# A graph layer with a routed feed-forward layer: gathering five chunks of every block's edge list while the edges are still being sorted, and the rest with the node stage

## What was changed

The chunks of a block are split: 5 chunks (`C1`) are gathered in a first pass, 13 (`C2`) in a second. After 16 pieces (`PA`) the five first chunks of each block are read from the table and turned into lists; a block that has fewer entries by then continues at entry 640 (`jump_made`), so that whatever comes later goes to the other 13 chunks. Pieces 17 to 51 are then sorted while 490 chunks (98 x 5) are gathered, picked and summed: the orders on DVE, PE, ACT and POOL are interleaved by a fixed plan (`picks_by`, `place_turn`, `count_turn`, `append_turn`), with about 12.6 chunks to a piece for 440 chunks, and 50 chunks after the last piece. The sums of the first pass go by ACT to SBUF and by SP to DRAM (`part_dram`). The second pass is the node stage with 13 chunks a block; it loads a block's partial sum, adds it, multiplies by -(diag + 1) on DVE (before, POOL did this scaling in the sort stage), and goes on as before. In PSUM, ranking and placing have one pair of banks each in place of two pairs, since the sums of the gathers and the lists need the others. The gathers in sum are still 1,764.

```diff
+    PA, C1 = 16, 5
+    C2 = CH - C1
+    NP1 = NT * C1
+    BACK = NPC - PA - 1
+    PEND = NP1 - 50
+    LEAD = 8
...
+        def picks_by(h):
+            return (h + 1) * PEND // (2 * BACK)
+        def place_turn(q, g):
+            return max(0, picks_by(2 * (q - PA)) - LEAD) + 3 * g if q < NPC - 1 else PEND - LEAD + 3 * g
+        def count_turn(q, g):
+            return max(0, picks_by(2 * (q - PA - 2)) - LEAD) + 6 + 3 * g
+        def append_turn(q):
+            return picks_by(2 * (q - PA + 1) + 1) + 6 if q < NPC - 2 else PEND + 14 + 8 * (q - NPC + 2)
+        LIST_TURN = PEND + 30
...
 # SP
-            sp.wait_ge(app, 16 * NGRP)
-            sp.dma_start(tabs[0:NT, :, :], tab_rows[:, 0:CAP, :]).then_inc(tab_in, 16)
+            sp.wait_ge(app, 16 * 2 * PA)
+            sp.dma_start(tabs[0:NT, 0:C1 * P, :], tab_rows[:, 0:C1 * P, :]).then_inc(tab_in, 16)
+            for t in range(NT):
+                if t == LIST_TURN // C1 - 1:
+                    sp.wait_ge(app, 16 * NGRP)
+                    sp.wait_ge(list_used, 1)
+                    sp.dma_start(tabs[0:NT, :, :], tab_rows[:, C1 * P:CAP, :]).then_inc(tab_in, 16)
+                part_store(t)
...
+                sp.dma_start(part_in[:, t % XR, :], part_dram[t * P:(t + 1) * P, :]).then_inc(x_got[t % XR], 16)
...
 # POOL
-            for q in range(NPC):
+            for q in range(PA):
                 for g in range(2):
                     append(q, g)
-                if q < NG:
-                    ln_scale(q)
+            for b in range(LNB):
+                pool.wait_ge(ln_out[b], 16 * len(range(b, NG, LNB)))
+            pool.wait_ge(list_used, 1)
+            for i in range(NP1):
+                fetch(i, i // C1, i % C1)
+                for q in range(PA, NPC):
+                    if append_turn(q) == i:
+                        append(q, 0)
+                        append(q, 1)
...
             for s in range(SLOTS):
-                for c in range(CH):
+                for c in range(C2):
...
 # ACT
+            def part_copy(t):
+                act.wait_ge(mm_done, (t + 1) * C1)
+                if t >= 2:
+                    act.wait_ge(part_out[t % 2], 16 * (t // 2))
+                act.copy(part_sb[:, t % 2, :], bank(6 + t % 2, 0, D)).then_inc(part_made, 1)
...
 # PE
+            for i in range(NP1):
+                t, c = i // C1, i % C1
+                if c == 0 and t >= 2:
+                    pe.wait_ge(part_made, t - 1)
+                add_rows(i, t, c == 0, c == C1 - 1)
+                for g in range(2):
+                    for q in range(PA, NPC):
+                        if place_turn(q, g) == i:
+                            place(q, g)
+                    for q in range(PA + 2, NPC):
+                        if count_turn(q, g) == i:
+                            count_before(q, g)
+                if i == LIST_TURN:
+                    pe.wait_ge(tot_made, 1)
+                    pe.matmul(bank(0, 0, 1), onesf[0:NT, :], tot[0:NT, 2:3], start=True, stop=True).then_inc(tot_sum, 1)
+                    pe.wait_ge(tab_in, 32)
+                    for n, c0 in enumerate(range(C1, CH, 5)):
+                        pe.wait_ge(list_copied, 2 * (n + 1))
+                        turn_lists(c0, min(CH, c0 + 5), C1)
...
 # DVE
+            for k in range(BACK):
+                q = PA + 1 + k
+                first_picks(i0, picks_by(2 * k))
+                rank_piece(q)
+                first_picks(picks_by(2 * k), picks_by(2 * k + 1))
+                i0 = picks_by(2 * k + 1)
+                spread_parts(q)
+                if k >= 1:
+                    join_parts(q - 2)
+                    append_at(q - 2)
...
             def make_e4(t):
-                dve.wait_ge(mm_done, (t + 1) * CH)
+                b = t % 2
+                dve.wait_ge(mm_done, NP1 + (t + 1) * C2)
                 dve.wait_ge(xn_made, t + 1)
+                dve.tensor_tensor(e1[:, b, :], bank(6 + b, 0, D), part_in[:, t % XR, :], ALU.add).then_inc(e1_step, 1)
+                dve.wait_ge(e1_step, 2 * t + 1)
+                dve.tensor_tensor(e1[:, b, :], e1[:, b, :], neg_diag[:, :], ALU.mult).then_inc(e1_step, 1)
+                dve.wait_ge(e1_step, 2 * t + 2)
                 if t >= 2:
                     dve.wait_ge(e4_turned, t - 1)
-                dve.tensor_tensor(e4[:, t % 2, :], bank(6 + t % 2, 0, D), xnt[:, t % 2, :], ALU.add).then_inc(e4_made, 1)
+                dve.tensor_tensor(e4[:, b, :], e1[:, b, :], xnt[:, b, :], ALU.add).then_inc(e4_made, 1)
```

More of the change, by code:

```diff
@@ L200, in gnn_moe_layer @@
         r, r_end = region(HELD)
-        tabs = r([CAP, 2])
-        src_tmp = r([CH, NT], I32)
-        assert r_end() <= tmp_at
+        tabs = r([C2 * P, 2])
+        src_tmp = r([C2, NT], I32)
+        assert C1 <= C2 and r_end() <= HELD + 3 * EP
         r, r_end = region(HELD)
@@ L261, in gnn_moe_layer @@
         ln_out = [sem(f"ln_out{i}") for i in range(LNB)]
-        ln_step, ln_mean, ln_sq, ln_norm, ln_xn, ln_xs = (
-            sem(n) for n in ("ln_step", "ln_mean", "ln_sq", "ln_norm", "ln_xn", "ln_xs"))
+        ln_step, ln_mean, ln_sq, ln_norm, ln_xn = (
+            sem(n) for n in ("ln_step", "ln_mean", "ln_sq", "ln_norm", "ln_xn"))
         kb_iota, kb_made, cut_a, cut_b, plane_made, left_made = (
@@ L279, in gnn_moe_layer @@
         pick_made, mm_done = sem("pick_made"), sem("mm_done")
+        part_made = sem("part_made")
+        part_out = [sem(f"part_out{i}") for i in range(2)]
+        e1_step = sem("e1_step")
         x_got = [sem(f"x_got{i}") for i in range(XR)]
@@ L554, in _, with fetch @@
             pool.wait_ge(tab_zero, 48)
-            pool.wait_ge(diag_ok, 1)
-            for q in range(NPC):
+            for q in range(PA):
                 for g in range(2):
                     append(q, g)
-                if q < NG:
-                    ln_scale(q)
+            def fetch(i, t, c):
+                if i >= RR:
+                    pool.wait_ge(mm_done, i - RR + 1)
+                pool.indirect_dma_start(
+                    out=rows[:, i % RR, :], out_offset=None, in_=xs_tab[:, :],
+                    in_offset=bass.IndirectOffsetOnAxis(ap=l_idx[:, c, t:t + 1], axis=0)).then_inc(g_in[i % RR], 16)
+            for b in range(LNB):
[7 more added lines that the diff above has]
+                        append(q, 1)
             pool.wait_ge(flag_ok, 1)
             ok = pool.value_load(ok_i[0:1, 0:1], min_val=0, max_val=P)
-            for b in range(LNB):
-                pool.wait_ge(ln_out[b], 16 * len(range(b, NG, LNB)))
             with pool.If(ok < 1):
-                pool.wait_ge(f_zero, 16 * NZ)
+                pool.wait_ge(tab_zero, 48 + 16 * (NZ + NG))
                 def general_group(s, first):
@@ L610, in _ @@
             for s in range(SLOTS):
-                for c in range(CH):
+                for c in range(C2):
                     if s < NT:
-                        fetch(s, c)
-                    if c == 8 and send_group(s) is not None:
+                        fetch(NP1 + s * C2 + c, s, C1 + c)
+                    if c == 6 and send_group(s) is not None:
                         send_tokens(send_group(s))
@@ L736, in drain @@
                     n = 2 * q + g
-                    if n:
+                    k = pos_col(n)
+                    if n == 2 * PA:
+                        act.wait_ge(jump_made, 1)
+                    elif n:
                         act.wait_ge(pos_made, n)
-                    act.activation(posn[0:NT, n + 1:n + 2], cnt[0:NT, n:n + 1], ACT.Identity, bias=posn[0:NT, n:n + 1]).then_inc(pos_made, 1)
-            for q in range(NPC):
+                    act.activation(posn[0:NT, k + 1:k + 2], cnt[0:NT, n:n + 1], ACT.Identity, bias=posn[0:NT, k:k + 1]).then_inc(pos_made, 1)
+            for q in range(PA):
                 drain(q)
@@ L746, in _, with list_weights @@
                     ln_scale(q - 1)
[L748 to L751, removed]
+            def list_weights(c0, c1):
+                act.wait_ge(list_turned, c1)
+                act.copy(l_w[:, c0:c1, :], bank(5, 0, (c1 - c0) * NT).rearrange("p (a b) -> p a b", b=NT)).then_inc(list_copied, 1)
+            def part_copy(t):
[3 more added lines that the diff above has]
+                act.copy(part_sb[:, t % 2, :], bank(6 + t % 2, 0, D)).then_inc(part_made, 1)
+            list_weights(0, C1)
+            for q in range(PA, NPC):
+                if place_turn(q, 1) < C1 - 1:
+                    drain(q)
+            for t in range(NT):
+                part_copy(t)
+                for q in range(PA, NPC):
+                    if (place_turn(q, 1) + 1) // C1 - 1 == t:
+                        drain(q)
+                if LIST_TURN // C1 - 1 == t:
+                    for c0 in range(C1, CH, 5):
+                        list_weights(c0, min(CH, c0 + 5))
             act.wait_ge(flag_ok, 1)
@@ L861, in _, with count_before @@
```

(139 more changed lines are left out.)

140 lines of the change are left out of this document (64 added, 76 removed).

## The computation

```python
def gnn(x, edge_row, edge_col, edge_val, weight, learnable_diag, bias):
    gathered = edge_val[:, None] * x[edge_col]
    e1 = jax.ops.segment_sum(gathered, edge_row, num_segments=12500)
    e4 = x - e1 * (learnable_diag + 1.0)
    return e4 @ weight + bias

x = x + gnn(layernorm(x), src, dst, edge_weight, ...)
x = x + ffn(layernorm(x), ...)   # router: each node to one of 8 experts, capacity 1563;
                                 # relu(row @ w1 + b1) @ w2 + b2, scaled by the router's share
```

## Where the time went without the edit

| | |
|---|---|
| median of 3 runs | 4036.76 us (4036.13 to 4039.09) |
| the profiled execution's own time | 4033.63 us |
| its span | 4031.9 us |
| mean granted PE clock | 0.816 |
| PE busy | 2863.7 us (71%) |
| DVE busy | 2142.2 us (53%) |
| POOL busy | 2225.0 us (55%) |
| ACT busy | 592.0 us (15%) |

### Its profile

How to read it: one execution, slowest core, us unless ns; L and a number is a source line. 1 busy time by engine, 2 the same in 40 slices (tenths; PEclk the granted TensorE clock), 3 DMA queues, 4 the chain that set the end, 5 groups by cost and what they waited for, 6 DMA issues and landing times. The chain is left out here.

```text
span 4031.9 us, 41902 instructions
## 1 busy us (share of the span) xinstructions
PE 2863.7 (71%) x13057; PEld 2034.1 (50%) x13057; DVE 2142.2 (53%) x5766; ACT 592.0 (15%) x1345; POOL 2225.0 (55%) x2266
## 2 busy tenths in 40 slices
PE   3445666646766767766676676666767669999998
PEld 2334555533443444434344443444434459999997
DVE  7999999962333233232333323333233257777776
ACT  2222111110101011010110101111011013222222
POOL 1322111127777777777777777777777723333333
PEclk8777887877777877688777777877877779999999
DMA  3225100014444444444444444444444433333321
GB/s 94 95 95 183 51 6 6 6 41 120 120 122 123 121 120 123 119 124 120 119 123 120 121 121 120 123 121 120 120 121 145 115 93 101 98 101 99 114 79 41
DMA packets 230344, 413.83 MB, mean 103 GB/s; under 512 B 47864, under 2 KB 151892, under 8 KB 229908
## 3 DMA queue, kind: packets, MB, share of 16 engines
q0 software_dynamic: 105760, 270.63, 23.7%
q1 hardware_dynamic: 124374, 140.54, 10.8%
HBM read 313.01 MB, written 107.58 MB: 104 GB/s over the span
## 5 line engine op out<-in xcount | busy, mean ns | idle before, releaser
L597 POOL DMA_INDIRECT big<-xs_tab,big x1764 | 1681.6, 953 | 561.0 <-issue 286.4
L941 PE MATMUL ps<-big 128*128 128x256 f32 x3528 | 1453.5, 522 | 723.1 <-DMA big<-xs_tab,big 635.4
L941 PEld LDWEIGHTS ps<-big 128*128 128x128 f32 x3528 | 721.2, 244 | 1319.2 <-issue 969.5
L885 PE MATMUL ps<-big 128*128 128x288 bf16 x1664 | 321.2, 370 | 330.8 <-DVE big L1172 330.8
L1279 DVE TENSOR_SCALAR big<-iota_f,big 128x128 f32<-128x128 f32 x1764 | 481.2, 360 | 10.3 <-PE ps L941 8.8
L550 POOL DMA_INDIRECT tab<-big,idx_app x104 | 106.4, 1023 | 673.9 <-DVE idx_app L1187 466.8
L885 PEld LDWEIGHTS ps<-big 128*128 128x128 bf16 x1664 | 244.2, 154 | 401.4 <-issue 337.3
L1286 DVE TENSOR_TENSOR big<-ps,big 128x256 f32<-128x256 f32 x98 | 41.6, 424 | 716.4 <-PE ps L941 716.4
L1172 DVE TENSOR_TENSOR big<-big 128x768 bf16<-128x768 bf16 x624 | 300.9, 560 | 1.8
L1036 PE MATMUL ps<-w_hi,hid_hi 128*128 128x256 f32 (+1 forms) x1024 | 290.6, 284 | 0.1
L1036 PE MATMUL ps<-w_hi,hid_lo 128*128 128x256 f32 (+1 forms) x1024 | 288.0, 281 | 0.0
(11 more groups left out here) (183 smaller groups left out, 3608.1 us busy)
## 6 DMA issues: line engine op xcount, KB each, us to landing
big<-xs_tab,big POOLq DMA_INDIRECT x1764, 2.8
buf_dram<-big SPq DMA_DIRECT2D x69, 258.0 KB, 3.3
big<-buf_dram SPq DMA_DIRECT2D x33, 516.0 KB
big<-in_L_ffn_w_dram SPq DMA_DIRECT2D x16, 1024.0 KB, 6.2
xs_tab<-big SPq DMA_DIRECT2D x14, 896.0 KB, 4.1
x_dram<-big SPq DMA_DIRECT2D x98, 128.0 KB, 2.0
big<-in_x_dram SPq DMA_DIRECT2D x97, 128.0 KB, 2.9
out_dram<-big SPq DMA_DIRECT2D x97, 128.0 KB, 3.0
```

The source lines that it names most:

```text
L597: pool.indirect_dma_start(out=rows[:, i % RR, :], out_offset=None, in_=xs_tab[:, :], in_offset=bass.IndirectOffsetOnAxis(ap=l_idx[:, c, t: ...
L885: mm = pe.matmul(placed, oh_b[:, q % 2, :, g * GW + c], pl[:, g, :, c // 2, :, c % 2], start=(c == 0), stop=(c == GW - 1))
L941: pe.matmul(bank(6 + t % 2, 0, D), pick[:, i % RS, :], rows[:, i % RR, :], start=(c == 0), stop=(c == CH - 1)).then_inc(mm_done, 1)
```

## Measured

Run time went down by 3.2%.

The changed kernel takes 3907.16 us (median, 3903.99 to 3910.15) beside 4036.45 us before: ratio 0.9682, 95% interval 0.9668 to 0.9696. It saves 129 us, less than half of the 281 us that were forecast, and lies above the range of 3715 to 3825.

A forecast was written before the change was run, and what follows sets the result against it. POOL's issue of indirect DMAs was to bound both passes: gathers from 420 us, 35 pieces to 1148, second pass from 1228 to 2954 instead of 3235, saving 281 us. Forecast 3760 us, range 3715 to 3825.

The forecast's parts named there:

- The stage in which time is saved: Node stage: bound by POOL's issue of indirect DMAs, 1.258 us each; 490 gathers fewer take off 616 us.
- The larger traffic and the longer DVE chain: Second pass: 25 MB of partial-sum traffic and more DVE work lie beside POOL's 17.6 us a block, costing nothing.
- What bounds the first pass: Sort overlapped with gathers: POOL bounds a piece at 20.1 us, closely followed by PE; 20.8 us with mutual waiting.
- the price of a POOL instruction: First pass: 1.258 us for each gather, 12.6 gathers a piece making 15.8 us, plus 4.3 for an append pair.
- The other two engines' terms: First pass, per piece: DVE 17.3 us and PE 19.0 us, both below POOL's 20.1.
- PE's price of 0.82 us a chunk: First pass: PE takes 8.7 us plus 12.6 x 0.82 a piece, 19.0 us at the low clock.
- The strongest way to the other side: First pass: engines wait in turn, 29 us a piece, overlap gains nothing, about 4045 us; slower was given 0.04.
- When the first pass starts: Sort stage, 36 pieces of 12.8 us before its end: first lists read at about 404 us, gathers start near 420.
- the step from the 32nd append to the first gather: List step before the first pass: 16 us for five chunks, where 18 chunks had taken 25 us.
- The sum: Whole kernel: node-stage work ends at 2954 us in place of 3235, 281 us saved.

## Afterwards

### Why the prediction was wrong: the way was right, the size was not

**The stage in which time is saved: right.** The claim was that the node stage is bound by POOL's issue of indirect DMAs at 1.258 us each, and that 490 gathers fewer shorten it by 616 us. From first to last gather this stage took 2335 us before and 1724 us after, 611 us less, still at 318 POOL instructions in 400 us. The larger traffic and the longer DVE chain behind each block's sum cost nothing there, as forecast.

**What bounds the first pass: right in name, wrong in size.** POOL was said to bound it, at 20.1 us a piece and 20.8 with waits. POOL does bound it, at 26.8 us a piece: 6 us more, 35 times. The term that was mis-sized is the price of a POOL instruction: I took 1.258 us from start to start, 0.95 of them busy, from two stretches in which POOL's instructions were not held, the node stage and the gap in which the appends fell. In the overlapped stretch they were busy for 1.36 us on average, because they met DVE's sort operations. The first pass took 1005 us instead of 808. The other two engines' terms were not too low: per piece DVE was busy for 16.6 us where 17.3 were forecast, and PE for 16.4 where 19.0 were. (PE's price of 0.82 us a chunk, called that of the low clock, was the mean over the whole trace, at a granted clock of 0.82.)

**The main cause of the missing gain: POOL's indirect DMAs are held while DVE works with both inputs in SBUF.** Per piece DVE runs twelve `tensor_tensor` multiplications back to back for 5.7 us. The POOL instruction that falls on them takes 6.0 us instead of 0.95. Over the first pass POOL's 562 instructions were busy for 232 us more than 0.95 us each, 175 of them in 34 instructions of 6 us. Three runs settle it. With single picks put between the same multiplications no POOL instruction over 2.6 us was left, the first pass took 860 us, and the kernel 3760.6 us instead of 3907.2. With the second factor read from PSUM the run was 10.5 us long and held no gather; the first pass took 830 us, and the kernel 3731.5 us, though DVE had more to do. With both factors in SBUF and the run again 10.5 us long, a POOL instruction was held for 10.85 us each piece, and the kernel took 4106.8 us. So it is not the length of the run nor its 16-bit double rate (both slow variants lack it), but the second input from SBUF; and it is not the DMA queue, which carried the same appends, gathers and stores in all three.

The Trainium skill, page "SBUF — State Buffer", section "Who interferes with whom", says that a DVE instruction with two SBUF inputs contends with a GpSimd instruction that reads SBUF. The indirect DMAs of this kernel take their lists of rows from SBUF tiles, and the trace agrees: 0.95 us becomes 6.0. The same section infers that `tensor_tensor` leaves the making of DMA descriptors alone. The 10.85 us measured here show that an indirect DMA as a whole is not left alone; whether its reading of the list or its making of descriptors stands still was not tried. The Trainium skill, same page, section "Summary: rules for kernel authors", says that the one that issues second is blocked until the first finishes; here it was blocked until a run of twelve instructions without a break had finished.

**The strongest way to the other side** was said to be mutual waiting by the fixed orders: DVE's 17.3 us and half of PE's 19 in series, put at 29 us a piece. That sum was wrong, the two terms make 26.8. The measured piece is 26.8 us as well, but this is chance, as the cause is another: POOL's instructions were long, and the idle time before them was 0.30 us of issue each and some 2.1 us a piece between the two appends. DVE's waits for PE (some 10 us a piece before it can rank) follow from POOL's pace: they fell to 5.9 us with the picks between the multiplications and to nothing with the factor in PSUM.

**When the first pass starts: too late by 47 us, by three errors of which two nearly cancel.** The 32nd append was put at 404 us and came at 331. Of these 73 us, 19 were my arithmetic: the last pieces take 12.8 us, but the mean over the last 36 is 13.4 (the 29 appends between 600 and 800 us already give 13.8), and the kernel before had that append at 384.7 us already. The other 53 are a gain of the change that I had left out, and 44 of them are shown to come from one part of it: POOL's scaling of `x`, 3.95 us in each of 14 pieces, held DVE (an operation of 0.19 us took 3.61 under it), and the change takes it from POOL. The kernel before with only this part changed had the append 44 us earlier and took 3989.9 us, 45.5 us less. The remaining 9 us were not taken apart. I had looked at POOL's low load in the sort stage and taken its work there for free. Against it, the step from the 32nd append to the first gather took 41.5 us where I had 16: the reading of the table stands on SP's queue behind the loop that clears `buf_dram`. With that loop spread over the first pass the step took 11.5 us, and the append itself came 11 us earlier: POOL waited 2.1 to 3.3 us for each of the last three appends to land, where it had waited 4.6 to 6.5 us beside the clearing. In sum the first gather came 41 us earlier, and the kernel took 3871.4 us, 36 us less. That the start missed by only 47 us, and to the good side, is luck.

**The sum.** Forecast 281 us saved; 197 lost in the first pass and 47 won at its start: 281 - 197 + 47 = 131, measured 129. The rest nearly cancels: the second pass 2 us shorter than forecast, what follows the last gather 4 us shorter than before, and the last gather of the kernel before at 3228 us where I had 3235.

### What to carry to other kernels

When work moves under another engine's stage, the price of an instruction from where it ran alone is a lower bound: look in the trace for what the other engine does at that moment, and at why the rows at hand were undisturbed (here DVE's order had kept appends and multiplications apart). For POOL beside DVE, count DVE's operations with both inputs in SBUF and the length of their unbroken runs. A run can be broken up by DVE work with one SBUF input that has to be done anyway, which gave 147 us here, or one input can be put into PSUM, which gave 176 although it made each multiplication slower. Before an early start is priced, follow the queue of the engine that has to issue the first transfer, and before something is moved out of its way, follow what stands behind the new place and which engine waits for it to be done: the clearing put between the passes stopped POOL for 64 us.

### What the runs showed of the hardware

- A POOL indirect DMA of 0.95 us took 6.0 us when it fell on twelve back-to-back DVE operations with both inputs in SBUF (5.7 us), 10.85 us when they took 10.5 us, and 0.95 us when one input was in PSUM.
- One pick (a `tensor_scalar` with one SBUF tensor input, 0.35 to 0.48 us) after every second multiplication was enough to let POOL in: the longest instruction was then 2.6 us.
- The other way round, a DVE operation of 0.19 us took 3.61 us under a POOL `tensor_tensor` of 3.95 us.
- A 128x768 multiplication took 0.48 us in a run with both inputs 16-bit in SBUF, and 0.87 us with one float32 input, whether that lay in SBUF or in PSUM.
- The profile books such a hold as busy time of the held instruction, not as a wait: POOL was "busy" for 76% in both passes and did 30% less work in the first.
